# A Hough and Haar-wavelet network on eight cores: Hough sums and 3x3 convolution by 32x32 tiles of TensorE, the images in two halves, the fallback's flag read last

## The chip, the cores and the metric

The kernel runs as one program on the 8 cores of a Trainium2 chip. Each core computes the whole first block (its batch norms need all 8 images) and the second block for one image, its own. The metric is the device time in microseconds of the slowest core. Before the change it is 157.81 us, the median of 3 runs (156.75 to 158.38).

## The reference

```python
# block 0, on x (8, 128, 32, 32); vote is a 0/8 matrix (1024 pixels x 89*30 bins)
y = conv1x1(x, W_to, b_to)                              # 128 -> 32 channels
total = maximum(vote.sum(axis=0), 1.0)
ht = einsum('bcp,pq->bcq', relu(y), vote) / total       # Hough sums: 89 rho x 30 theta
z = conv(ht, W_filt 9x1 along rho) + b_filt
z = relu(batchnorm(z))                                  # statistics over all 8 images
iht = einsum('bcq,pq->bcp', relu(z), vote) / W          # back to pixels
h2 = conv3x3(concat([y, iht]), W_cat) + b_cat           # 64 -> 32 channels
x1 = batchnorm(x + conv1x1(h2, W_from, b_from))         # statistics over all 8 images
# block 1, on each image: Haar transform, 1x1 fusion, batch norm, relu; spatial gate by a
# 7x7 convolution of mean and max; channel gate by a small MLP; 1x1 projection, batch norm,
# relu; inverse Haar transform, + x1
```

## The kernel before

The 8 images with 32 channels each fill the 128 partitions twice: image b = 4g + j lies in half g (0 or 1) at partitions 32j to 32j+31. `bank[i]` are the eight PSUM banks of 512 columns. Every engine runs its own list of instructions in the written order; semaphores tie them together. Float32 products are recorded as two MATMULs each; float32r products, with operands split into a high and a low part, as one.

1. **Load and project.** SP (the sync engine, which issues loads) asks for the 8 images, then for the votes in 4 chunks of two halves (`raw`), then weights. `project_in` (L551) makes y; DVE makes relu(y) (`r_sb`, L1132), PE transposes it (L566), ACT and DVE copy it as `rT` high and low.
2. **Hough sums.** `hough(c)` (L590) multiplies both halves of images by chunk c of the votes, 128 products for the four chunks; `vote_totals` (L605) counts votes. ACT and DVE copy the sums to `ht`; `move` (L388) carries them by 16 DMAs to `htm`, whose partitions are (rho within its block of four, channel) instead of (image, channel). `ht_norm` (L343, on DVE and POOL) multiplies by 1/total, and ACT and DVE split the result into `ht4` high and low.
3. **3x3 convolution, y part.** It multiplies 96 rows (three row shifts times 32 channels) by 32 columns of weights. So `img_y` must hold y three times, shifted by a row: nine DMAs (`shift_y`, L337, SP and POOL) and three copies on ACT make it. `conv3` (L612) then issues, for each of 2 halves x 2 half images x 3 column shifts, four products that lie in four column groups of the array, one per image: 24 such groups for y and iht together, 12 each. `conv3_y(0)` and one step of `conv3_y(1)` stand ahead of the rho convolution in PE's list, the others at waits behind it.
4. **Rho convolution and statistics.** 9 products per image (L661), z to SBUF on ACT, its statistics on DVE, `zsum` and `zm2` aggregated by two small products (L672), then scale and shift (L1235).
5. **Back.** z is normalized (L963), transposed (L685), split into `zT` high and low (L858, L1241) and multiplied by the transposed votes `tiles` (L703), 96 products. `iht_to_pad` (L875) writes the result into `pad`.
6. **Looks.** The kernel uses only part of the votes and splits operands; that is exact only if the other votes are zero and the used ones have few mantissa bits. `look` and `look_at_piece` read them: 15 pieces of `rest`, ten on ACT (L886), five on DVE (L1246), in eight slots. POOL sums the findings over partitions (L509), DVE adds them up (L1262). PE, ACT and DVE load that flag (L328) and branch past a long fallback; on PE the branch stands between the last back product and the convolution of iht.
7. **3x3 convolution, iht part.** 24 DMAs (`shift`, L332) make `img_i`; they wait until the pieces that lie in its memory are looked at. Then `conv3_iht(t)` and `project_h2(t)` alternate for 4 quarters: h2 is split into high and low, and each image's 512 columns take three products with a 128x128 weight that is zero outside its image (L802, 48 products).
8. **v and its statistics.** 16 DVE operations (`v_tiles`, L1313) add x and sum, 16 ACT operations (L1043) square. Then scale and shift and x1 (L1347, L1060).
9. **Block 1** from L822 on to the two DMAs of `out`. `keep_clock` (L560) issues products whose result nobody reads.

## Time and profile before

| | |
|---|---|
| median of 3 runs | 157.81 us (156.75 to 158.38) |
| the profiled execution | 158.31 us |
| its span on the slowest core (core 1) | 156.5 us; the other cores 150.2 to 156.2 us |
| mean granted TensorE clock, core 1 | 0.912 of full |
| busy: PE, weight loads, DVE, ACT, POOL | 77%, 51%, 46%, 44%, 20% of the span |
| DMA | 29.38 MB in 9603 packets, of which 1893 are under 512 B |

The span runs from a core's first to its last instruction; 1.8 us of the profiled execution's time lie around it. Busy shares are averages over the nine stages, which have different limits.

### The profile page before, as it was taken

To read this page: it belongs to the slowest core of one execution; us is meant where nothing else is said; L and a number is where in the kernel's file an instruction comes from. 1 tells how busy PE (TensorE), PEld (TensorE's weight loads), DVE (VectorE), ACT (ScalarE), POOL (GpSimd) and SP (SyncE) were. 2 spreads that over 40 slices of the span, in tenths; PEclk is the share of its full clock that TensorE was granted. 3 is DMA by queue.
4 is the path that set the end of the run, shared out by engine and by line. 5 is a ranking of instruction groups with operands and counts; after the bars stand their busy time and mean duration, and the time that the engine had idled before them with its cause. 6 is when DMAs were issued, how large, how long until landed. Compare 5 with 4: busy or idle time off the path is not lost.

```text
span 156.5 us, 2015 instructions; the slowest of 8 cores (150.2 to 156.5 us)
## 1 busy us (share of the span) xinstructions
PE 120.8 (77%) x727; PEld 79.2 (51%) x727; DVE 72.3 (46%) x152; ACT 69.0 (44%) x131; POOL 31.9 (20%) x62
## 2 busy tenths in 40 slices
PE   0199999998059999989975889600999999999820
PEld 0012449997012499825854768400226538887610
DVE  0041569677005987752537361301017458932281
ACT  0030647599001278779416570301015579872140
POOL 6100005400004700000000040150523003047083
PEclk9999999999655999999997799995579999999995
DMA  4899999999989988899999989999930000000003
GB/s 29 249 336 293 338 332 325 224 219 214 214 209 211 226 220 352 181 227 223 217 332 350 336 257 213 241 239 214 253 85 8 0 0 0 0 6 0 0 0 134
DMA packets 9603, 29.38 MB, mean 188 GB/s; under 512 B 1893, under 2 KB 3277, under 8 KB 9229
## 3 DMA queue, kind: packets, MB, share of 16 engines
q1 hardware_dynamic: 8581, 26.28, 62.3%
q0 software_dynamic: 864, 2.79, 8.3%
q8 instruction: 8, 0.13, 0.4%
q10 hardware_dynamic: 144, 0.13, 0.2%
q14 instruction: 6, 0.05, 0.1%
HBM read 21.35 MB, written 0.52 MB: 140 GB/s over the span
## 4 chain that ended last, share of the span: by engine, by line
PE 44%; DMA 32%; SPq 6%; ACT 5%; issue 4%; POOL 4%; DVE 2%; POOLq 0%; ACTq 0%
PE bank L612 14%; DMA late_piece<-rest 12%; DMA img_y<-pad 10%; PE bank L661 8%; PE bank L802 8%; DMA X<-x 6%; PE bank L551 6%; DMA img_i<-pad 5%; PE bank L560 4%; SPq L332 4%; POOL img_y L337 2%; ACT late_piece L886 1%; SPq L414 1%; PE bank L822 1%; PE bank L837 1%
## 5 line engine op out<-in xcount | busy, mean ns | idle before, releaser
L703 PE MATMUL bank<-tiles,zT 120*128 120x512 f32 (+2 forms) x96 | 20.5, 372 | 1.2 <-DVE zT L1241 1.2
L612 PE MATMUL bank<-img_i,w 96*32 96x512 f32 x96 | 13.8, 728 | 9.1 <-issue 9.1
L703 PEld LDWEIGHTS bank<-tiles,zT 120*128 120x128 f32 x96 | 16.6, 201 | 5.1 <-DVE zT L1241 1.5
L612 PE MATMUL bank<-img_y,w 96*32 96x512 f32 x96 | 14.1, 724 | 6.3 <-DMA img_y<-pad 6.3
L551 PE MATMUL bank<-X,wto 128*32 128x512 f32 x32 | 12.6, 684 | 7.7 <-DMA X<-x 7.7
L590 PE MATMUL bank<-ring,rT 128*128 128x180 f32 (+4 forms) x128 | 14.8, 276 | 0.0
L590 PEld LDWEIGHTS bank<-ring,rT 128*128 128x128 f32 x128 | 14.5, 191 | 0.2 <-issue 0.2
L1043 ACT ACTIVATE devs<-X,small 128x512 f32<-128x512 f32 x16 | 11.4, 711 | 3.5 <-DVE X L1313 1.9
L612 PEld LDWEIGHTS bank<-img_i,w 96*32 96x32 f32 x96 | 3.5, 129 | 17.7 <-issue 17.7
L661 PEld LDWEIGHTS bank<-ht,w_rho_r 128*128 128x128 f32 x72 | 12.0, 188 | 0.9 <-issue 0.8
L1313 DVE SCALAR_TENSOR_TENSOR X<-bank,vec,X 128x512 f32<-128x512 f32 x16 | 11.2, 748 | 2.4 <-PE bank L802 2.4
L661 PE MATMUL bank<-ht,w_rho_r 128*128 128x360 f32 (+1 forms) x72 | 12.3, 331 | 0.0
L332 POOL DMA_DIRECT2D img_i<-pad x8 | 4.2, 528 | 39.8 <-ACT pad L875 39.8
L802 PE MATMUL bank<-h,wfrom_r 128*128 128x512 f32 x48 | 12.0, 401 | 0.0
L802 PEld LDWEIGHTS bank<-h,wfrom_r 128*128 128x128 f32 x48 | 8.8, 188 | 4.4 <-issue 2.5
L551 PEld LDWEIGHTS bank<-X,wto 128*32 128x32 f32 x32 | 2.9, 121 | 15.6 <-issue 12.6
L858 ACT ACTIVATE ht<-htm 128x360 fp32r<-128x360 f32 x8 | 3.9, 498 | 14.4 <-DVE htm L343 14.4
L612 PEld LDWEIGHTS bank<-img_y,w 96*32 96x32 f32 x96 | 3.2, 128 | 13.2 <-issue 13.2
L886 ACT ACTIVATE late_piece<-late_piece 128x1040 f32<-128x1040 f32 x8 | 8.5, 1066 | 2.9 <-DMA late_piece<-rest 2.9
L343 POOL TENSOR_TENSOR htm<-htm,total 128x360 f32<-128x360 f32 x4 | 4.9, 1238 | 19.9 <-DMA htm<-ht 19.9
L560 PE MATMUL bank<-h,wfrom_r 128*128 128x512 f32 x31 | 8.8, 413 | 0.0
L343 DVE TENSOR_TENSOR htm<-htm,total 128x360 f32<-128x360 f32 x4 | 3.5, 904 | 9.8 <-DMA htm<-ht 9.8
(163 smaller groups left out, 177.1 us busy)
## 6 DMA issues: line engine op xcount, KB each, us to landing
late_piece<-rest SPq DMA_DIRECT2D x11, 520.0 KB, 12.3
X<-x SPq DMA_DIRECT2D x8, 512.0 KB, 11.2
img_i<-pad SPq DMA_DIRECT2D x16, 136.0 KB, 7.2
back_piece<-rest SPq DMA_DIRECT2D x4, 520.0 KB, 15.3
tiles_in<-votet SPq DMA_DIRECT2D x1, 1920.0 KB, 13.3
img_y<-pad POOLq DMA_DIRECT2D x6, 272.0 KB, 10.3
raw<-votec SPq DMA_DIRECT2D x4, 360.0 KB, 15.4
htm<-ht SPq DMA_DIRECT2D x16, 90.0 KB, 4.1
```

Source lines behind the costliest of these rows:

```text
L332: return queue.dma_start(image[CW * dy:CW * dy + CW, J * g + j, :, :].rearrange("p r c -> p (r c)"), pad[CW * j:CW * j + CW, g, dy:dy + HH ...
L343: ops.tensor_tensor(htm[:, b, :], htm[:, b, :], total[:, 0:SEG], ALU.mult).then_inc(sem(done), 1)
L551: mm = nc.tensor.matmul(bank[2 * g + h][CW * j:CW * j + CW, :], wto[:, :], X[:, J * g + j, 512 * h:512 * h + 512], start=True, stop=True, ...
L560: nc.tensor.matmul(o, weights, data, start=True, stop=True)
L590: mm = nc.tensor.matmul(bank[o + g][:, cols[k]], rT[:, l, k, g, :], votes_of(ring, c, k), start=(k == 0 and l == 0), stop=(k == KP - 1 and ...
L612: mm = nc.tensor.matmul(bank[6 - 2 * g + h][CW * j:CW * j + CW, :], w3[:, part, dx, :], img[0:3 * CW, J * g + j, 16 * h:16 * h + 16, dx:dx ...
L661: mm = nc.tensor.matmul(bank[b % 4][:, c0:c0 + n], w_rho_r[:, wl, s, :], ht4[:, hl, b, ZSEG - n:ZSEG], start=first, stop=(s == 2 and hl == 1))
L703: mm = nc.tensor.matmul(bank[banks + r][:, a * BR * BC:b * BR * BC], zT[0:WROWS, g, n, l, t, :, :].rearrange("p j c -> p (j c)"), tiles[0: ...
L802: mm = nc.tensor.matmul(bank[i % 4][:, :], wfrom_r[:, wl, j, :], h2[:, hl, g, h, :], start=(n == 0), stop=(n == 2))
L886: nc.scalar.activation(pieces[SLOTS[i]][:, :], pieces[SLOTS[i]][:, :], ACT.Abs, accum_out=rest[:, NCH + i:NCH + i + 1]).then_inc(sem("rest ...
L1043: nc.scalar.activation(devs[:, i % 2, :], X[:, J * (t // 2) + j, 512 * (t % 2):512 * (t % 2) + 512], ACT.Square, bias=small[:, 20:21], acc ...
L1313: V.scalar_tensor_tensor(v, bank[i % 4][:, :], vec[:, V_BFROM:V_BFROM + 1], v, ALU.add, ALU.add, accum_out=vsum[:, i:i + 1]).then_inc(sem( ...
```

## The change

- **Order of loads.** Images 0 to 3, then all votes, `w_rho`, images 4 to 7, weights; then `tiles` and pieces.
- **Halves one after the other.** `hough(g, t)` makes chunk t of half g. Half 0 goes through Hough sums and rho convolution first; `project_in(1)` and the transposes of half 1 stand between its rho convolutions; then half 1.
- **Hough sums spread by TensorE.** `spread(g)` copies the sums from (image, channel) to (rho, channel) partitions with 16 products of a 32x32 identity block, 360 columns each, at 16 tile positions. `move` and its 16 DMAs go. `ht_norm` runs on DVE alone and reads PSUM.
- **3x3 convolution by 32x32 tiles.** `conv_step` makes one of the 9 taps for all 8 images: 16 products of 32 rows x 32 columns x 512, at 16 tile positions, straight from `pad` (y) or `pad_i` (iht). `img_y`, `img_i`, their 33 DMAs and three ACT copies go. The y taps stand as 1 behind the rho convolutions, 1 + 1 at the statistics, 1 behind them, 2 ahead of the first back product, 1 ahead of half 1's, 2 behind the last; the 9 iht taps follow.
- **h2 in plain float32.** h2 lies as (quarter, channel) per image; 16 products of 32 rows x 128 columns x 512, four at a time in four row groups, replace 48. v is made by 8 DVE operations of 1024 columns in two banks, and squared by 8 ACT operations. 3 `keep_clock` products stand at most of the waits for v, and 11 (before 20) behind the last.
- **Looks.** ACT looks at 7 pieces (L880), DVE at 8 in four pairs (L1153: one operation, maximum over two pieces read as integers). Three of ACT's and the last of DVE's pairs stand behind iht's copy to `pad_i`. A look at used votes reads them in two halves at once.
- **Flag last.** The flag is loaded and the branch taken after block 1 and, on ACT, after the DMA of `out`; the fallback repeats the tail.

```diff
-            for b in range(B):
+            for b in range(J):
                 sp.dma_start(X[:, b, :], ins["x"][b]).then_inc(sem(f"x_in{b}"), 16)
...
+            for b in range(J, B):
+                sp.dma_start(X[:, b, :], ins["x"][b]).then_inc(sem(f"x_in{b}"), 16)
...
+            def spread(g):
+                pe.wait_ge(sem("ht_act"), 2 * g + 2)
+                pe.wait_ge(sem("ht_dve"), 2 * g + 2)
+                for j in range(J):
+                    for t in range(RB):
+                        mm = nc.tensor.matmul(bank[HOUGH_BANKS[g][j]][CW * t:CW * t + CW, 0:SEG],
+                                              ident[CW * j:CW * j + CW, CW * j:CW * j + CW], ht[CW * j:CW * j + CW, t, :],
+                                              start=True, stop=True, tile_position=(CW * j, CW * t), skip_group_check=True)
+                    mm.then_inc(sem("spread_ps"), 1)
...
-            def conv3(part, img, g, h, dx):
-                for j in range(J):
-                    mm = nc.tensor.matmul(bank[6 - 2 * g + h][CW * j:CW * j + CW, :], w3[:, part, dx, :],
-                                          img[0:3 * CW, J * g + j, 16 * h:16 * h + 16, dx:dx + WW],
-                                          start=(part == 0 and dx == 0), stop=(part == 1 and dx == 2),
-                                          tile_position=(0, CW * j))
-                return mm
+            def conv_step(part, image, tap):
+                dy, dx = tap // 3, tap % 3
+                for q in range(NQT):
+                    g, h = q // 2, q % 2
+                    for j in range(J):
+                        mm = nc.tensor.matmul(bank[4 + j][CW * q:CW * q + CW, :], w3[CW * j:CW * j + CW, part, tap, :],
+                                              image[CW * j:CW * j + CW, g, HP * h + dy:HP * h + dy + HP, dx:dx + WW],
+                                              start=(part == 0 and tap == 0), stop=(part == 1 and tap == 8),
+                                              tile_position=(CW * j, CW * q), skip_group_check=True)
+                return mm
...
+                    for q in range(NQT):
+                        mm = nc.tensor.matmul(bank[o + q][:, :], wfrom[CW * q:CW * q + CW, :], h2[CW * q:CW * q + CW, j, :],
+                                              start=True, stop=True, tile_position=(CW * q, 0))
...
+            tail(0)
+
             flag = flag_of(pe)
             with pe.If(flag != 0):
```

The order of PE's list shows two of the places. Before, behind the last Hough product (names: `bank` a PSUM bank, `w_85` the 3x3 weights, `ht_55` the split `ht4`), PE's list reads:

```order
124 L590 MATMUL bank<-ring,rT 128x240
125 L612 MATMUL bank<-img_y,w_85 32x512 x28
126 L661 MATMUL bank<-ht_55,w_rho_r 128x420
127 L661 MATMUL bank<-ht_55,w_rho_r 128x360 x8
128 L661 MATMUL bank<-ht_55,w_rho_r 128x420
```

Now, behind the vote totals (L578), it reads (`psum` is any bank, `ht_52` the split `ht4`, L567 is `spread`, L520 `project_in`, L535 the transposes):

```order
69 L567 MATMUL psum<-ht,ident 32x360 x16
70 L529 MATMUL psum<-ones 128x256 x3
71 L597 MATMUL psum<-ht_52,w_rho_r 128x420
72 L597 MATMUL psum<-ht_52,w_rho_r 128x360 x8
73 L597 MATMUL psum<-ht_52,w_rho_r 128x420
74 L597 MATMUL psum<-ht_52,w_rho_r 128x360 x8
75 L520 MATMUL psum<-X,wto 32x512 x8
76 L597 MATMUL psum<-ht_52,w_rho_r 128x420
77 L597 MATMUL psum<-ht_52,w_rho_r 128x360 x8
78 L535 MATMUL psum<-ident,r_sb 128x128 x8
```

The convolution of y no longer stands ahead of the rho convolution, and the second half's projection and transposes moved between the first half's rho convolutions.

Between the last back product and block 1, PE's list read before (its numbers 217 to 362, ahead of these, are the flag, the branch and the fallback):

```order
363 L612 MATMUL bank<-img_i,w_85 32x512 x24
364 L802 MATMUL bank<-h_74,wfrom_r 128x512 x12
365 L612 MATMUL bank<-img_i,w_85 32x512 x12
366 L802 MATMUL bank<-h_74,wfrom_r 128x512 x12
367 L612 MATMUL bank<-img_i,w_85 32x512 x12
368 L802 MATMUL bank<-h_74,wfrom_r 128x512 x24
369 L560 MATMUL bank<-h_74,wfrom_r 128x512 x20
```

and reads now (L608 is `conv_step`, L738 the product with `wfrom`, L529 `keep_clock`):

```order
195 L608 MATMUL psum<-pad,w_95 32x512 x32
196 L608 MATMUL psum<-pad_i,w_95 32x512 x144
197 L738 MATMUL psum<-h_64,wfrom 128x512 x8
198 L529 MATMUL psum<-rT 128x512 x3
199 L738 MATMUL psum<-h_64,wfrom 128x512 x4
200 L529 MATMUL psum<-rT 128x512 x3
201 L738 MATMUL psum<-h_64,wfrom 128x512 x4
202 L529 MATMUL psum<-rT 128x512 x20
```

The 48 products of the iht part became 144 small ones, the 48 with `wfrom` became 16, and the flag's branch moved out of this place.

## Rows read from the trace of the kernel before

**Rows 1.** The page's part on the chain that ended last, by line

```profile
PE bank L612 14%; DMA late_piece<-rest 12%; DMA img_y<-pad 10%; PE bank L661 8%; PE bank L802 8%; DMA X<-x 6%; PE bank L551 6%; DMA img_i<-pad 5%; PE bank L560 4%; SPq L332 4%; POOL img_y L337 2%; ACT late_piece L886 1%; SPq L414 1%; PE bank L822 1%; PE bank L837 1%
```

**Rows 2.** That chain in order of time: start us, us, what

```profile
28.62 15.88 DMA img_y<-pad
...
44.74 8.98 PE bank L612 x56
53.72 12.28 PE bank L661 x72
...
105.36 3.92 issue
109.29 8.28 PE bank L612 x48
...
120.56 2.71 PE bank L612 x24
```

**Rows 3.** PE's timeline: start us, us, line, operands, count, idle before

```profile
17.24 4.39 PE L551 MATMUL bank<-X,wto 128*32 128x512 f32 x16
...
22.89 10.98 PE L590 MATMUL bank<-ring,rT 128*128 128x240 f32 x96
33.80 0.86 PE L605 MATMUL bank<-ring,ones_half 128*32 128x240 bf16 x32
...
73.56 3.99 PE L703 MATMUL bank<-tiles,zT 120*128 120x512 f32 x16
77.39 1.04 PE L685 MATMUL bank<-ident,z 128*120 128x128 f32 x8
...
90.72 9.48 PE L703 MATMUL bank<-tiles,zT 120*128 120x512 f32 x48 [1.21 <-DVE zT L1241]
...
139.26 1.96 PE L822 MATMUL bank<-X,fus 128*128 128x128 f32 x16
```

**Rows 4.** DVE's timeline, same columns

```profile
36.05 0.57 DVE L1170 STREAM_TRANSPOSE totalT<-bank 128x384 f32<-128x384 f32 x1
...
37.13 0.58 DVE L1173 STREAM_TRANSPOSE total<-tot_col 128x384 f32<-128x384 f32 x1
...
54.19 0.52 DVE L343 TENSOR_TENSOR htm<-htm,total 128x360 f32<-128x360 f32 x1
...
66.02 0.60 DVE L1212 BATCH_NORM_STATS2 zst<-bank 128x6 f32<-128x420 f32 x1 [0.26 <-PE bank L661]
...
70.20 0.22 DVE L1235 SCALAR_TENSOR_TENSOR small<-small,vec 128x1 f32<-128x1 f32 x1
...
134.10 0.75 DVE L1313 SCALAR_TENSOR_TENSOR X<-bank,vec,X 128x512 f32<-128x512 f32 x1
...
134.79 0.75 DVE L1313 SCALAR_TENSOR_TENSOR X<-bank,vec,X 128x512 f32<-128x512 f32 x1
```

**Rows 5.** ACT's timeline, same columns

```profile
30.64 0.78 ACT L858 ACTIVATE ring<-raw 128x690 fp32r<-128x690 f32 x1 [0.22 <-DMA raw<-votec]
...
67.23 1.06 ACT L886 ACTIVATE late_piece<-late_piece 128x1040 f32<-128x1040 f32 x1
...
135.65 0.71 ACT L1043 ACTIVATE devs<-X,small 128x512 f32<-128x512 f32 x1
...
138.02 0.82 ACT L1060 ACTIVATE X<-X,small 128x512 f32<-128x512 f32 x1 [0.68 <-DVE small L1344]
...
154.03 0.37 ACTq L1086 DMA_DIRECT2D out<-res  x1
```

**Rows 6.** The page's GB/s in 40 slices of 3.9 us, and its images' loads

```profile
GB/s 29 249 336 293 338 332 325 224 219 214 214 209 211 226 220 352 181 227 223 217 332 350 336 257 213 241 239 214 253 85 8 0 0 0 0 6 0 0 0 134
...
X<-x SPq DMA_DIRECT2D x8, 512.0 KB, 11.2
```

**Rows 7.** The table of stretches: PE busy (count), granted clock, DMA, GB/s

```profile
109.30:112.00 2.70, 2.70 (x16) 0.50 1.03 259
```

**Rows 8.** The flag's tile: PE's load of it, duration ns, start us

```profile
L328 PEldq TENSOR_LOAD <-inexact x1: 490/490/490, 100.8 to 100.8; - x1
```

More of the change, by code:

```diff
@@ new lines, in _ @@
+            for t in range(RB):
+                hough(0, t)
+            vote_totals()
+            spread(0)
+            warm_ones(WARM_SPREAD[0])
+            pe.wait_ge(sem("w_rho_r"), 2)
+            rho_conv(0)
+            rho_conv(1)
+            project_in(1, [(j, h) for h in range(2) for j in range(J)])
+            rho_conv(2)
+            pe.wait_ge(sem("ht_norm"), 2)
+            transposes_r(1)
+            rho_conv(3)
+            for t in range(RB):
+                hough(1, t)
@@ new lines, in _, with conv_y @@
+            spread(1)
+            pe.wait_ge(sem("z_sb"), 3)
+            warm_ones(WARM_SPREAD[1])
+            for b in range(J, B):
+                rho_conv(b)
+            y_steps = iter(range(9))
+            def conv_y(n):
+                for _ in range(n):
+                    conv_step(0, pad, next(y_steps))
+            pe.wait_ge(sem("w3_in"), 16)
+            pe.wait_ge(sem("ht_norm"), B)
+            conv_y(Y_FIRST)
+            for n, ready in enumerate(("zsum_ok", "zm2_ok")):
+                pe.wait_ge(sem("z_sb"), 6)
@@ L855, in _ @@
+                tail(1)
         @block.scalar
@@ L899, in _ @@
+            round_votes(*ROUND_ACT[0])
             rT_hi(0)
             rT_hi(1)
+            y_to_pad(0)
             y_to_pad(1)
-            round_votes(*ROUND_ACT[0])
+            round_votes(*ROUND_ACT[1])
+            ht_act(0, 0)
+            for c, half in ROUND_ACT[2:]:
+                round_votes(c, half)
+            ht_act(0, 2)
+            act.wait_ge(sem("w_rho_in"), 16)
+            copy(w_rho_r[:, 0, :, :], w_rho[:, :, :]).then_inc(sem("w_rho_r"), 1)
+            for b in range(3):
+                ht4_hi(b)
@@ L989, in _, with h2_act @@
-            act.wait_ge(sem("wfrom_in"), 16)
-            copy(wfrom_r[:, 0, :, :], wfrom[:, :, :]).then_inc(sem("wfrom_r"), 1)
+                look_at_pieces(BACK_LOOKS.count(m))
+            for i in range(3):
+                act.wait_ge(sem("iht_ps"), i + 1)
+                iht_to_pad(i, "iht_sb")
+            look_at_pieces(len(ACT_LOOKS) - LOOKS_STATS - len(BACK_LOOKS))
+            def h2_act(j, run):
+                act.wait_ge(sem("h2_ps"), due("h2_ps", 1, run))
+                nc.scalar.activation(h2[:, j, :], bank[4 + j][:, :], ACT.Identity,
+                                     bias=vec[:, V_BCAT:V_BCAT + 1]).then_inc(sem("h2_act"), 1)
@@ L1079, in _ @@
[L1079 to L1086 removed]
+                tail(1)
@@ new lines, in _ @@
+            ht_norm(0)
+            ht_norm(1)
+            ht4_lo(0)
+            ht_norm(2)
+            ht4_lo(1)
+            ht_norm(3)
+            ht4_lo(2)
+            ht4_lo(3)
+            relu_y(2)
+            relu_y(3)
+            z_stats(0)
+            rT_lo(2)
+            rT_lo(3)
+            for b in range(1, J):
+                z_stats(b)
+            ht_dve(1, 1)
+            ht_dve(1, 3)
+            ht_norm(J)
+            for b in range(J + 1, B):
+                ht_norm(b)
+                ht4_lo(b - 1)
@@ L1268, in _ @@
+            tail(0)
             any_chain = [0]
@@ L1421 @@
         w_any[j, :, :, j, :] = wfilt.transpose(1, 2, 0)
-    wfrom = np.zeros((J, CW, J, C), x.dtype)
-    for j in range(J):
-        wfrom[j, :, j, :] = f(L0_conv_W_from).T
     arrays = {
```

1022 lines of the change are left out of this document (470 added, 552 removed).

## The prediction

> **What bounds the kernel now.** I read first the chain of work that ended last, then the four engines' timelines along it, then granted clock and loads. The chain by line [rows 1] is not one engine's: the convolution's products (L612) lead with 14%, and DMAs (`rest`, `img_y`, `img_i`) follow. In order of time [rows 2] the reader sees where PE stands still: `img_y`'s DMAs are waited for until 44.7, then 9.0 us of y convolution delay the rho convolutions until 53.7; behind the last back product (90.72 + 9.48 = 100.2 [rows 3]) nothing runs on PE until 109.3. The clock is at 1.2 GHz there (granted 0.50 [rows 7]), so the first 24 iht products (48 records) take 8.3 us, where a later 12 (24 records) take 2.7 [rows 2]. So the kernel is bound by a chain in which PE works, but for long stretches on work that stands in the way, or waits for data being moved.
>
> **Unit costs.** One group of four float32 products in four column groups: 2.71/3 = 0.90 us [rows 2]. A Hough product: 10.98/96 = 0.114. An image's rho convolution: 12.28/8 = 1.53. Back products: from 73.56 to 100.20 are 26.6 us with waits; its two ends and a transposed block are in [rows 3]; the 96 products alone are 20.5 (the last 48 take 9.5, the first 16, 4.0; the 32 between I count with 7.1). A DVE operation of 360 columns takes 0.52; v's of 512 follow each other every 0.70 [rows 4].
>
> **The change as a schedule**, in us from the span's start; half 0 and half 1 are g.
> - *Half 0 to the first Hough product.* PE began half 1's projection at 17.24, right behind half 0's transposes [rows 3]; with a copy of 512 columns (0.75 like v's [rows 4]) Hough starts at 18.0. 64 products at 0.114: 25.3. Are the votes there? The last half chunk was taken at 30.64 [rows 5]; now 4 images of 512 KB less are ahead of it, 2.1 MB at 0.33 MB/us = 6.3 us [rows 6], so 24.3 at latest, and earlier since no `img_y` DMA mixes in; rounding 0.8. It nearly touches, I take 25.5.
> - *To the first rho convolution.* Vote totals 0.86 [rows 3] cover copies and spread. DVE's four operations on the totals took from 36.05 to 37.13 + 0.58 [rows 4], 1.7; then `ht_norm` 0.5 and ACT's copy 0.5: 25.5 + 0.9 + 1.7 + 1.0 = 29.1.
> - *Half 0's rho, half 1's y.* 4 x 1.53, projection now in two groups of four, 1.8 (was 4.39 [rows 3]), transposes 1.4: 9.3, at 38.4. Images 4 to 7 end at about 30 by their place in the loads, needed at 32.
> - *Half 1.* Hough 7.3, then sums out 0.5, first spread 0.5, norm 0.5, copy 0.5: 47.7. Rho 6.1: 53.8.
> - *Statistics.* Last statistics to scale and shift: from 66.02 to 70.42 [rows 4], 4.4: 58.2. Before: 70.4. **Gain 12.2.**
> - *Back.* Before 3.1 from there to the first back product; now one tap more, 0.9: 62.2. Products 20.5, two transposed blocks 2 x 1.0, one tap 0.9: 85.6. The looks stand in cover: three ACT looks (1.05 each [rows 5]) behind `zT` 1 lie under the first back products (4.0), two DVE pairs under the same; without it they cost up to 3. Loads: tiles 0 and pieces follow the images without a gap; 15.5 MB end with tiles 2 (images 4.2, votes 3.0, tiles 4.5, six pieces 3.2, weights), which at 0.33 MB/us is done by about 55, needed at 66. Before: 100.2. **Gain 14.6 so far**, of it 1.2 the wait for `zT` and more for late tiles.
> - *Convolution and v.* Two y taps (1.9) cover the copy to `pad_i`; nine iht taps. A tap is 16 products of 512 columns in 16 positions. No row has that. Below it can't fall under one group's streaming, 0.90. Above stand four groups of four, 3.6. Which is nearer? Vote totals stream 32 products with 32 weight loads in 0.86 [rows 3], 27 ns a pair; a tap is 32 such pairs (two records each), also 0.86. So issue and array meet at 0.9; I take 0.95: 8.6, at 96.1. The copy of h2 0.7, products with `wfrom` 0.9, releases 0.4: 98.1. A v operation of 1024 columns lies between 1.1 and 2 x 0.70 = 1.40; with one start and one accumulator read saved I estimate 1.25, eight 10.0: 108.1. PE's 0.9 per image pair and 3 `keep_clock` products (0.6) hide under 2.5. Before: 134.79 + 0.75 = 135.5. **Gain 27.4.**
> - *Rest.* The last square ended 136.46 (135.65 plus the read of its sum [rows 5]), 0.9 behind v; now of double size, 1.4: 109.5. From there to the end were 20.0; block 1's first products began at 139.26 [rows 3], behind 20 `keep_clock` products, though x1 was ready at 138.84 (138.02 + 0.82 [rows 5]); with 11 that 0.4 goes: 129.1.
> - *Flag.* PE's load of it took 0.49 at 100.8 [rows 8]; its next product came at 109.3, while the DMA it also waited for was there at 105.36 and 3.92 us are left as issue [rows 2]. That hole was in the chain and is gone. In its place ACT loads the flag and jumps behind its `out` DMA, issued 154.03 + 0.37 = 154.4 [rows 5], when 2.1 us of DMA landing remain: 0.5 for the load, as on PE, and a jump between 0 and 3.9, of which I take 3.0: 3.5 - 2.1 = 1.4 beyond the end, bounds 0 and 2.3. Span 130.5.
>
> **Sum.** 156.5 - 27.4 + 0.5 - 0.4 + 1.4 = 130.6 (rounding apart, the 130.5 above); with the 1.8 around the span 132.4, against 158.31 of the profiled execution. That stood 0.5 above the median 157.81, so 131.9: I predict **132.0 us**.
>
> A rule of the Trainium skill weighed at the tap: TensorE: Matmul & The Clock Gate, Part 3, measured speedup, states for K = 32 and N = 512 3.07 times for 4 tiles and 10.6 times for 16. By it a pack of 16 would cost (16/10.6)/(4/3.07) = 1.16 of a pack of 4, an estimate of 1.05 us here and 0.9 us more in the sum; no row before shows 16 tiles.
>
> **Rivals.**
> 1. *Issue-bound taps.* The burst of 27 ns a pair is only 32 pairs long and stands behind a Hough stream of 114 ns a product, during which instructions can pile up; a stretch of 288 pairs has no row. At double the interval, 54 ns, a tap is 1.73: nine iht taps +7.0, the five y taps in the back stage and ahead of iht +3.9, those at the statistics +3.1 less cover, about +14: 146. For it: no long row faster than 57 ns an instruction. Against: the burst shows no slowing.
> 2. *Half clock in the tail.* Around v PE now has 0.6 to 0.9 us work per 1.25; before it was busy throughout. Granted 0.50 followed 9 us of idle [rows 7]. Block 1's PE work in the chain (1.96 for the fusion [rows 3], the gate's products, the projection's, the keepers) doubles: +4.6: 136.6.
> 3. *Loads late.* If tiles or pieces stream at 0.21 MB/us (the level of slices 8 to 14 [rows 6]) and not 0.33, tiles 2 are done at 70 and not 55, and back waits; but those slices hold the small `htm` and image DMAs, which go. +4: 136.
> 4. *Slower than before.* Row groups don't run side by side, only the four column groups: a tap is 4 x 0.90 = 3.6. 14 taps +2.65 each = 37, the statistics' 4 taps +6, two spreads and `wfrom` +8, so about 180. Against: nothing in the trace before, which never uses row groups; for no change the tap would have to be about 0.95 + 26/17 = 2.5.
> 5. *More than forecast.* Gaps I carried over close too (copies, releases): 126.
>
> The skill's same page, Part 1 (the section on the 56 ns interval), speaks against the change: with hardware decode off, the sequencer spends about 62 ns per MATMUL. A tap's 32 would then take 2.0 us, near rival 1 and somewhat worse, an estimate of 19 us more; with decode on its floor is 25 ns and binds nothing. The burst of 27 ns a pair agrees with the latter.
>
> **How the numbers follow.** Forecast (128 to 136) 0.61; rival 1 0.12; rival 2 0.13; rival 3 0.05; rival 4 0.04; rival 5 0.05. The range 127.5 to 141 holds forecast, rivals 2 and 3 and leaves out 1, 4 and most of 5: 0.19. The unknown costs make it: v at 1.1 to 1.40 (-1.2, +1.2), the jump (-1.4, +0.9), a tap at 0.90 to 1.3 (-0.7, +4.6). This kernel's time can be told from no change to about 1%: faster by over 1% 0.95, within 1% 0.01, slower 0.04.
>
> **What would show it.** Right: scale and shift of z at about 58, last back product at 86, a tap at 0.9 to 1.05, v ending at 108, square's end to the end of the span 21. Wrong: MATMUL intervals of over 30 ns inside a tap (rival 1), granted clock under 1.00 behind v (rival 2), DVE's rounding of tiles waiting for a DMA (rival 3), PE idle between transposes and Hough for votes. Most of all it would be wrong if the chain at the end leads to ACT's jump or a queue, not to POOL's last operation.

## The result and the profile after

The changed kernel takes **133.12 us** (median of 4 runs, 132.65 to 133.74), against 157.28 us for the kernel before beside it (4 runs, 156.66 to 158.38): a ratio of 0.846, 95% interval 0.839 to 0.853. The forecast was 132.0 us. The profiled execution took 132.72 us, its span on the slowest core (core 3) is 130.9 us, where the forecast's sum had 130.5; the other cores have 128.9 to 130.4 us. All cores have a mean granted clock of 0.981 to 0.989 (before, 0.899 to 0.931). Every ratio compares only executions in the chip's usual state, while the medians take in all executions, of which some are slower by a few per cent with a lower clock on one die.

The page of after, the GB/s in slices of 3.3 us and the chain by engine, answers [rows 1, 6]:

```profile
GB/s 26 210 313 299 313 314 316 323 332 180 225 178 181 366 362 183 198 224 229 190 355 352 277 341 262 15 0 5 5 0 0 5 0 0 0 0 0 5 8 165
DMA packets 6485, 22.12 MB, mean 169 GB/s; under 512 B 1109, under 2 KB 1501, under 8 KB 6109
...
PE 55%; DMA 11%; DVE 9%; issue 7%; ACT 6%; SPq 6%; POOL 3%; POOLq 1%; DVEq 0%
```

Before, three DMA groups of [rows 1] (`rest`, `img_y`, `img_i`) held 27% of the chain and `X` 6%. Now DMAs have 11%, all of it the wait for the first votes; `rest` has no share of it. The line of GB/s also shows something not forecast, two troughs of 178 to 229, to which the section on the loads of tiles comes back.

PE's timeline of after (start us, us, line, operands, count, idle before), which answers [rows 3]:

```profile
16.41 4.70 PE L555 MATMUL psum<-ring,rT 128*128 128x240 f32 x36
...
25.41 0.88 PE L578 MATMUL psum<-ring,ones_half 128*32 128x240 bf16 x32
...
29.34 2.91 PE L597 MATMUL psum<-ht,w_rho_r 128*128 128x420 f32 x16 [0.73 <-ACT ht L848]
...
38.35 7.32 PE L555 MATMUL psum<-ring,rT 128*128 128x240 f32 x64
46.39 0.90 PE L567 MATMUL psum<-ht,ident 32*32 32x360 f32 x32 [0.72 <-DVE ht L1124]
...
48.38 6.29 PE L597 MATMUL psum<-ht,w_rho_r 128*128 128x420 f32 x36
...
61.54 2.35 PE L608 MATMUL psum<-pad,w 32*32 32x512 f32 x64
63.82 3.93 PE L684 MATMUL psum<-tiles_first,zT 120*128 120x512 f32 x16
...
80.21 5.61 PE L684 MATMUL psum<-tiles_later,zT 120*128 120x128 f32 x32
85.75 2.33 PE L608 MATMUL psum<-pad,w 32*32 32x512 f32 x62
...
87.72 9.91 PE L608 MATMUL psum<-pad_i,w 32*32 32x512 f32 x287
98.50 2.00 PE L738 MATMUL psum<-h,wfrom 32*128 32x512 f32 x16 [0.87 <-ACT h L971]
...
113.05 2.07 PE L754 MATMUL psum<-X,fus 128*128 128x128 f32 x16 [0.55 <-DVE X L1290]
```

There is no idle stretch over 0.9 us between 29.3 and 101 any more; the hole of 9 us behind the last back product [rows 2, 3] is gone. DVE's timeline of after, same columns, answers [rows 4]:

```profile
58.94 0.22 DVE L1227 SCALAR_TENSOR_TENSOR small<-small,vec 128x1 f32<-128x1 f32 x1
...
66.94 1.50 DVE L1143 CAST tiles_later<-tiles_later_in 120x2560 fp32r<-120x2560 f32 x1 [2.28 <-DMA tiles_later_in<-votet]
...
99.70 1.28 DVE L1268 SCALAR_TENSOR_TENSOR X<-psum,vec,X 128x1024 f32<-128x1024 f32 x1 [0.62 <-PE psum L738]
...
107.12 1.28 DVE L1268 SCALAR_TENSOR_TENSOR X<-psum,vec,X 128x1024 f32<-128x1024 f32 x1
...
108.32 1.28 DVE L1268 SCALAR_TENSOR_TENSOR X<-psum,vec,X 128x1024 f32<-128x1024 f32 x1
```

ACT's timeline of after, same columns, answers [rows 5]:

```profile
22.98 0.78 ACT L848 ACTIVATE ring<-raw 128x690 fp32r<-128x690 f32 x1 [0.49 <-DMA raw<-votec]
...
110.70 0.19 ACT L983 ACTIVATION_READ_ACCUMULATOR devs<-X,small 128x1 f32 x1
...
127.96 0.38 ACTq L1016 DMA_DIRECT2D out<-res  x1
```

The marks of the forecast, in us from the span's start, beside these rows:

| mark | before | forecast | after |
|---|---|---|---|
| votes' last half chunk taken | 30.64 | 24.3 at latest | 22.98 |
| Hough sums of half 0 end | - | 25.5 | 25.47 |
| first rho convolution | 53.7 | 29.1 | 29.34 |
| rho convolutions of half 1 begin | - | 47.7 | 48.38 |
| scale and shift of z | 70.4 | 58.2 | 59.16 |
| first back product | 73.56 | 62.2 | 63.82 |
| last back product ends | 100.2 | 85.6 | 85.8 |
| iht taps end | - | 96.1 | 97.63 |
| v begins, ends | -, 135.5 | 98.1, 108.1 | 99.70, 109.60 |
| last square | 136.46 | 109.5 | 110.89 |
| span's end | 156.5 | 130.5 | 130.9 |

The gain in the span, 25.6 us, is 11.3 at the statistics of z, 14.4 at the last back product and 25.9 at v's end; from the last square to the span's end both kernels take 20.0.

### The profile page after: what moved, and what is told of

It reads as the page before. It is cut to its first block, busy times and chain, and to the rows that moved or that the text cites. A ratio compares the mean times of both kernels' runs of the same rounds, so it can differ in the third digit from the quotient of the medians.

```text
span 130.9 us, 2813 instructions; the slowest of 8 cores (128.9 to 130.9 us)
## 1 busy us (share of the span) xinstructions
PE 112.7 (86%) x1177; PEld 77.6 (59%) x1177; DVE 64.3 (49%) x146; ACT 55.2 (42%) x101; POOL 18.4 (14%) x47
## 4 chain that ended last, share of the span: by engine, by line
PE 55%; DMA 11%; DVE 9%; issue 7%; ACT 6%; SPq 6%; POOL 3%; POOLq 1%; DVEq 0%
PE psum L684 14%; PE psum L608 14%; DMA raw<-votec 11%; PE psum L597 7%; PE psum L555 7%; SPq L407 4%; ACT devs L983 3%; PE psum L529 3%; PE psum L670 2%; PE psum L754 2%; PE psum L520 1%; PE psum L769 1%; SPq L411 1%; DVE zst L1138 1%; POOL lifted L373 1%
## 5 line engine op out<-in xcount | busy, mean ns | idle before, releaser
L555 PE MATMUL psum<-ring,rT 128*128 128x180 f32 (+4 forms) x128 | 15.6, 278 | 0.8 <-ACT ring L848 0.8
L555 PEld LDWEIGHTS psum<-ring,rT 128*128 128x128 f32 x128 | 14.9, 191 | 1.3 <-issue 1.1
L597 PE MATMUL psum<-ht,w_rho_r 128*128 128x360 f32 (+1 forms) x72 | 13.1, 334 | 0.8 <-ACT ht L848 0.7
L597 PEld LDWEIGHTS psum<-ht,w_rho_r 128*128 128x128 f32 x72 | 11.9, 188 | 2.4 <-issue 1.9
L529 PE MATMUL psum<-rT 128*128 128x512 f32 x37 | 11.5, 425 | 1.5 <-DVE X L1268 1.4
L684 PE MATMUL psum<-tiles_later,zT 120*128 120x512 f32 (+2 forms) x64 | 11.6, 335 | 0.0
L520 PE MATMUL psum<-X,wto 128*32 128x512 f32 x32 | 8.6, 597 | 2.6 <-DMA X<-x 2.6
L608 PE MATMUL psum<-pad,w 32*32 32x512 f32 x288 | 10.7, 602 | 0.1
L684 PEld LDWEIGHTS psum<-tiles_later,zT 120*128 120x128 f32 x64 | 9.8, 189 | 1.4
L608 PE MATMUL psum<-pad_i,w 32*32 32x512 f32 x288 | 10.1, 596 | 0.0
L1268 DVE SCALAR_TENSOR_TENSOR X<-psum,vec,X 128x1024 f32<-128x1024 f32 x8 | 9.8, 1280 | 0.6 <-PE psum L738 0.6
L529 PEld LDWEIGHTS psum<-rT 128*128 128x128 f32 x37 | 6.4, 189 | 6.1 <-DVE X L1268 4.5
L529 PE MATMUL psum<-ones 128*128 128x256 f32 (+1 forms) x20 | 7.8, 533 | 1.0 <-POOL ones L466 1.0
L608 PEld LDWEIGHTS psum<-pad_i,w 32*32 32x32 f32 x288 | 6.5, 103 | 3.0 <-issue 0.3
L880 ACT ACTIVATE image_piece<-image_piece 128x1040 f32<-128x1040 f32 x7 | 7.4, 1064 | 0.0
## 6 DMA issues: line engine op xcount, KB each, us to landing
tiles_first_in<-votet SPq DMA_DIRECT2D x1, 1920.0 KB, 19.8
tiles_later_in<-votet SPq DMA_DIRECT2D x1, 1200.0 KB, 20.8
```

What stands on the lines that cost most here:

```text
L520: mm = nc.tensor.matmul(bank[Y_BANKS[h]][CW * j:CW * j + CW, :], wto[:, :], X[:, J * g + j, 512 * h:512 * h + 512], start=True, stop=True, ...
L529: nc.tensor.matmul(o, weights, data, start=True, stop=True)
L555: mm = nc.tensor.matmul(bank[HOUGH_BANKS[g][t]][:, a * NTH:b * NTH], rT[:, l, k, g, :], votes_of(ring, t, k), start=(k == 0 and l == 0), s ...
L597: mm = nc.tensor.matmul(o[:, c0:c0 + n], w_rho_r[:, wl, s, :], ht4[:, hl, b, ZSEG - n:ZSEG], start=first, stop=(s == 2 and hl == 1))
L608: mm = nc.tensor.matmul(bank[4 + j][CW * q:CW * q + CW, :], w3[CW * j:CW * j + CW, part, tap, :], image[CW * j:CW * j + CW, g, HP * h + dy ...
L684: return nc.tensor.matmul(bank[banks + r][:, a * BR * BC:b * BR * BC], zT[0:WROWS, g, n, l, t, :, :].rearrange("p j c -> p (j c)"), tiles_ ...
```

## Experiments

Each kernel is one edit of the changed kernel, and one is an edit of the kernel before. They ran on three chips, where the kernel before had medians of 156.99, 158.1 and 157.52 us; ratios are to it. What an edit does is read from its ratio against 0.846, which is known to between 1 and 1.5%.

### What bounds a tap

**Half the columns of each iht product.** The other half of h2 goes without its iht part.

```diff
+                        n = HP // 2 if part else HP
-                        mm = nc.tensor.matmul(bank[4 + j][CW * q:CW * q + CW, :], w3[CW * j:CW * j + CW, part, tap, :],
-                                              image[CW * j:CW * j + CW, g, HP * h + dy:HP * h + dy + HP, dx:dx + WW],
+                        mm = nc.tensor.matmul(bank[4 + j][CW * q:CW * q + CW, 0:n * WW], w3[CW * j:CW * j + CW, part, tap, :],
+                                              image[CW * j:CW * j + CW, g, HP * h + dy:HP * h + dy + n, dx:dx + WW],
```

> The nine iht taps compute half of their columns (256 instead of 512 per product); the other half of h2 misses its iht part, and half of the products' columns are left out. In the changed kernel eleven taps took 11.82 us, 1.07 each, where four column groups alone took 0.90. Theory A (the array streams: sixteen tiles share it, a tap's length goes with its columns): a tap falls to about 0.55 to 0.6, the nine taps from 9.7 to 5.2, time 133.1 - 4.5 = about 128.6. Theory B (the sequencer feeds 32 pairs of weight load and product at 33 ns each, whatever their columns): a tap stays at 1.0 to 1.07 and the time within 1 us of 133.1. In between, the tap would be the larger of a floor (0.86 by the vote totals' 27 ns a pair) and the stream: about 0.86, time 131.2.

Measured: 129.75 us, ratio 0.825 (0.813 to 0.837). PE's timeline of this run:

```profile
87.32 4.19 PE L609 MATMUL psum<-pad_i,w 32*32 32x256 f32 x193
91.77 2.11 PE L609 MATMUL psum<-pad_i,w 32*32 32x256 f32 x94 [0.26 <-issue]
```

193 records in 4.19 us are 21.7 ns each, 0.70 us for the 32 of a tap. A full tap has 34 ns a record (9.91/287), 1.10 us by this row and 1.075 by the chain's 11.82 us for 11 taps. So records can come at 22 ns, and a full tap doesn't wait for its records to be issued. Nor does half the stream take half the time: it takes 0.65 of it. Whether 22 ns is as fast as records can come, or half a stream (0.45) with something on top as a full one has, isn't told apart.

**The order of the tiles**: row groups outside, column groups inside.

```diff
-                for q in range(NQT):
-                    g, h = q // 2, q % 2
-                    for j in range(J):
+                for j in range(J):
+                    for q in range(NQT):
+                        g, h = q // 2, q % 2
```

> A tap's 16 products are issued with the row group outside and the column group inside (four neighbours share rows), instead of the reverse. All is computed. Theory A (all 16 tiles run side by side, order of issue doesn't matter): 1.07 us a tap, 133.1 us. Theory B (a weight load runs beside products only where the row groups differ, so neighbours in the same rows wait for each other): a tap of 1.4 to 1.8, 18 taps of which about 16 are on the path, +5 to +12: 138 to 145 us.

Measured: 133.04 us, ratio 0.846 (0.838 to 0.855), and in PE's timeline the same 9.91 us:

```profile
88.39 9.91 PE L608 MATMUL psum<-pad_i,w 32*32 32x512 f32 x287
```

**Half the tile positions**: the iht part with column groups 0 and 1 alone, which leaves out the iht part for half of the images' rows.

```diff
-                for q in range(NQT):
+                for q in range(2 if part else NQT):
```

> Each iht tap makes only its first 8 products (column groups 0 and 1, 512 columns each) and leaves half the images' rows without the iht part. A full tap took 1.075 us, one with all 16 products at half the columns 0.73 to 0.75. Theory A: a tile position is bound by its own stream and weight load, four row groups and four column groups side by side, so that half the positions take as long: 0.90 to 1.07 a tap, the time stays at 132 to 133. Theory B: what is shared is the issue or the row groups' feed, so that half the products take half the time: 0.45 to 0.60 a tap, nine taps 4.3 to 5.6 less: 128 to 129 us.

Measured: 131.11 us, ratio 0.834 (0.823 to 0.845). PE's timeline of this run:

```profile
87.13 8.19 PE L608 MATMUL psum<-pad_i,w 32*32 32x512 f32 x143
```

Half the products take 8.19 of 9.91 us, 0.91 us a tap, which is the 0.90 of one group before [rows 2] whose products stream 512 columns. By the ratio the time fell by about 2 us where theory A had 0 to 1, and the trace has 1.7 of it. In kind theory A holds: a position's own stream sets 0.9, and 8 positions cost this as 4 did. The second eight positions come at 0.19 a tap together. What these 0.19 are (16 streams at once, or records that come at 34 ns and not 22) isn't told apart.

### Where the flag stands

**The flag ahead of the iht taps**, where the kernel before had it. The fallback lacks its repeated tail here; it isn't taken.

```diff
-            for tap in range(9):
-                mm = conv_step(1, pad_i, tap)
...
-            tail(0)
...
             flag = flag_of(pe)
             with pe.If(flag != 0):
...
-                tail(1)
+                pass
...
+            for tap in range(9):
+                mm = conv_step(1, pad_i, tap)
...
+            tail(0)
```

> The flag is loaded and the branch taken where the kernel before had it: ahead of the iht taps on PE, and ahead of h2 and v on ACT and DVE. Its fallback, which isn't taken, lacks the repeated tail. Looks end at 89.2 in the changed kernel, POOL's sum over partitions at 90.0, DVE's at about 90.6; PE's load of the flag then takes 0.5. Theory A (the wait and the jump both cost): the iht taps begin at 91.1 + 3 to 4 for the jump instead of at 87.7, so +6.5 to +7.5, plus 1 to 3 for half clock after the idle time, minus 0.5 at the end: about 141, with a hole in PE of 6 to 8 us. Theory B (the jump is fetched while PE waits and costs nothing; only the looks' end counts): taps at 91.2, +3.4: 136.5.

Measured: 143.66 us, ratio 0.906 (0.893 to 0.919), by the ratios some 9 us over the changed kernel, and near theory A, which had 8. PE's timeline, DVE's sum of the findings, and the table of stretches of this run (PE busy and count, PEld, DVE, ACT, POOL, granted clock, DMA, GB/s):

```profile
88.20 2.35 PE L608 MATMUL psum<-pad,w 32*32 32x512 f32 x64
97.00 7.53 PE L608 MATMUL psum<-pad_i,w 32*32 32x512 f32 x182 [6.45 <-issue]
...
92.52 0.17 DVE L1312 TENSOR_REDUCE inexact<-inexact 128x1 f32<-128x15 f32 x1 [2.36 <-POOL inexact L492]
```

```profile
91.00:98.00 7.00, 0.99 (x32) 0.48 (x33) 0.17 (x1) 0.70 (x2) 0.56 (x1) 0.65 0.02 5
98.00:102.00 4.00, 4.00 (x116) 2.12 (x98) 0.00 (x0) 0.00 (x0) 1.88 (x5) 0.75 0.02 4
```

PE stands still for 6.45 us. DVE's sum of the findings was there at 92.69, so the last 4.3 us are the load and the jump; and the granted clock is 0.65 and 0.75 up to 102, so that the taps take longer too. The kernel before had this wait in the same place, in the 9 us of [rows 2].

**No flag and no fallback.**

```diff
-            flag = flag_of(pe)
-            with pe.If(flag != 0):
+            if False:
...
```

> Neither flag nor fallback: PE, ACT and DVE end behind block 1, all else is as in the changed kernel. The prediction gave 1.4 us to ACT's load and jump behind the last DMA. By the trace, the span ends 2.56 us behind ACT's issue of out, where before it ended 2.1 behind: 0.5. Theory A: 0.5 us less, 132.6. Theory B (the jump is longer than the landing by 1.4): 131.7. Theory C (the DMA's landing ends last in any case): no change, 133.1.

Measured: 132.23 us, ratio 0.839 (0.828 to 0.849), which can't be told from the changed kernel's. ACT's timeline of this run, whose span is 133.0 us; of it only what lies behind the last issue is read, where PE's clock plays no part:

```profile
130.54 0.37 ACTq L1015 DMA_DIRECT2D out<-res  x1
```

From the end of this issue to the span's end are 2.07 us, in the changed kernel 130.9 - 128.34 = 2.56. So by the traces the flag at the end costs 0.5 us, less than the ratios can tell; the rest of it lies beside the landing of `out`.

### The order of the loads

**All 8 images ahead of the votes.**

```diff
-            for b in range(J):
+            for b in range(B):
                 sp.dma_start(X[:, b, :], ins["x"][b]).then_inc(sem(f"x_in{b}"), 16)
...
-            for b in range(J, B):
-                sp.dma_start(X[:, b, :], ins["x"][b]).then_inc(sem(f"x_in{b}"), 16)
```

> One part of the change undone: SP asks for all eight images ahead of the votes, as before the change. In the changed kernel the last half chunk of votes is taken at 22.98, and the prediction put the order of loads at 2.1 MB / 0.33 MB/us = 6.3 us for the votes. Theory A (votes bound the first half's Hough sums): last chunk taken at about 28.5 to 29.3, the rho convolutions begin 6 us later, and all behind: 139. Theory B (other things, the projection and the transposes of half 0, bound the start; votes only just): the delay is half of it, 136. Theory C (the second half's projection, which now has its images early, gives it back): 134.

Measured: 144.49 us, ratio 0.914 (0.906 to 0.922), 11 us and not 6 over the changed kernel. PE's timeline, two lines of ACT's and a stretch of this run:

```profile
23.66 14.01 PE L552 MATMUL psum<-ring,rT 128*128 128x240 f32 x64 [5.80 <-ACT rT L845]
...
42.16 3.03 PE L594 MATMUL psum<-ht,w_rho_r 128*128 128x420 f32 x16
...
22.32 0.80 ACT L845 ACTIVATE ring<-raw 128x720 fp32r<-128x720 f32 x1 [12.24 <-DMA raw<-votec]
...
29.20 1.64 ACT L845 ACTIVATE ring<-raw 128x780 fp32r<-128x780 f32 x2 [0.58 <-DMA raw<-votec]
```

```profile
30.00:38.00 8.00, 8.00 (x48) 7.74 (x51) 3.36 (x8) 1.72 (x4) 0.00 (x0) 0.50 0.27 69
```

ACT's list has the first rounding of votes ahead of the copy of `rT`, so half 0's transposes waited with the votes, PE stood idle 5.8 us, and the 64 Hough products then ran at granted 0.50, 1.2 GHz: 14.0 us against 9.1. It began with the wait; was the rest the clock, or late votes? The next run tells.

**The same with the idle time filled**: 15 `keep_clock` products in place of 1 ahead of the Hough sums.

```diff
-WARM_START, WARM_RT, WARM_SPREAD, WARM_V, WARM_NORM, WARM_L1 = 4, 1, (3, 2), 3, 11, (1, 1, 3, 2, 4)
+WARM_START, WARM_RT, WARM_SPREAD, WARM_V, WARM_NORM, WARM_L1 = 4, 15, (3, 2), 3, 11, (1, 1, 3, 2, 4)
```

> All 8 images ahead of the votes, as in the run before of that order, but with 15 `keep_clock` products of 256 columns (before 1) between half 0's transposes and its Hough sums, where PE stood idle for 5.8 us. Theory A: that run's 11.4 us over the changed kernel are two things, the wait for the votes (about 6) and a granted clock of 0.50 after it, under which the 64 Hough products took 14.0 us against 9.1. With the idle stretch filled the clock stays at 1.00, the Hough sums end about 1.5 us behind the last rounded votes (30), at 31.5, and the first rho convolution begins at 35.4 against 42.2: 133.1 + 6.1 = 139 us. Theory B: the Hough sums were slow because votes and their rounding came late, whatever the clock: rho begins at 42 again, 144.5 us.

Measured: 142.29 us, ratio 0.900 (0.887 to 0.914). PE's timeline of this run, on core 4:

```profile
22.44 4.42 PE L552 MATMUL psum<-ring,rT 128*128 128x240 f32 x36
27.47 4.04 PE L552 MATMUL psum<-ring,rT 128*128 128x150 f32 x28 [0.61 <-ACT ring L845]
...
35.37 3.24 PE L594 MATMUL psum<-ht,w_rho_r 128*128 128x420 f32 x18 [0.74 <-ACT ht L845]
...
71.32 1.05 PE L605 MATMUL psum<-pad,w 32*32 32x512 f32 x5 [1.66 <-issue]
72.30 5.53 PE L681 MATMUL psum<-tiles_first,zT 120*128 120x512 f32 x16
```

Up to the rho convolution theory A is borne out: begun at 35.37, expected 35.4, and 42.16 without the keepers. So 6.0 us of the shift are the wait. The 6.8 us between the two runs compare core 4 with core 3, where the last votes were taken 1.0 us later (29.20 against 28.16); on one and the same core the two runs differ by 4.3 to 6.9 us, most of it the clock, under which the 64 Hough products took 14.0 us. The whole time followed less than expected, 142.3 and not 139, and by the ratios only 2 us came back: behind the statistics there is a hole of 0.85 to 1.66 us at the same record on all eight cores, for which the profile names no releaser, and on the slowest core the clock fell behind it (granted 0.68 from 74 to 78 us). Why this hole came isn't settled.

### The loads of tiles

In the changed kernel DVE waited 2.28 us for the third part of `tiles`, taken at 66.94, with GB/s at 178 to 229 in the slices in which tiles are loaded.

**Loads of at most 1024 columns**, 4 KB a row, in place of 10 to 16 KB. DVE's wait counts the added loads.

```diff
-                sp.dma_start(tiles_of(0, a, b), ins["votet"][:, a:b]).then_inc(sem(f"tiles_in{n}"), 16)
+                for o in range(a, b, 1024):
+                    e = min(o + 1024, b)
+                    sp.dma_start(tiles_of(0, o, e), ins["votet"][:, o:e]).then_inc(sem(f"tiles_in{n}"), 16)
...
```

> The transposed votes are loaded by DMAs of 1024 columns each (4 KB per partition) in place of one DMA per window (16, 11 and 10 KB per partition): 4 + 3 + 3 DMAs for 3, same bytes. In the changed kernel GB/s falls to 180 to 225 in the slices in which these loads run, and is 350 to 366 where the pieces' 4 KB packets run alone; tiles 2 is taken at 66.9 where 55 was predicted. Theory A (large packets are slow): the low slices go up to 330 to 350, tiles 2 lands by 57 to 59, DVE's wait of 2.3 us ahead of its rounding goes, and the time is the same within 0.5 us, since PE does not wait for that rounding. Theory B (120 of 128 partitions load some engines twice): no change of the rate. Theory C (tiles bound more than the chain shows): 1 to 2 us faster.

Measured: 134.33 us (132.78 to 135.36) against 158.1, no gain over the changed kernel. The slices of its page, and DVE's timeline, where the wait is gone:

```profile
GB/s 30 170 323 298 317 322 296 311 326 234 255 244 360 342 114 238 245 237 294 395 237 283 226 326 98 5 0 5 5 0 0 5 0 0 0 0 0 5 7 164
```

```profile
65.68 1.49 DVE L1145 CAST tiles_later<-tiles_later_in 120x2560 fp32r<-120x2560 f32 x1
```

Slices 9 to 11 and 15 to 17 (the first slice is 0), in which these loads run, are at 234 to 255, against 178 to 229 with one load a part. The 360 and 342 behind them aren't theirs but the pieces' of `rest`, which have 128 rows and came at 362 and 366 in the changed kernel too.

**Tiles with 128 rows and not 120**, the added rows zero, one execution alone. The load's target takes in all 128 rows.

```diff
-        "votet": votet,
+        "votet": np.concatenate([votet, np.zeros((128 - WROWS, votet.shape[1]), x.dtype)], axis=0),
...
```

> The transposed votes get 8 rows of zeros, so each window's DMA covers 128 partitions, with packets of 16, 11 and 10 KB as in the changed kernel. Theory A (large packets are slow): the slices stay at 180 to 225 GB/s, tiles 2 taken at 67 to 68. Theory B (120 rows divide badly over 16 DMA engines): 330 GB/s and tiles 2 at 57 to 59.

Measured: 135.08 us. The slices of its page, and the first part's load there and in the changed kernel (KB, us to landing):

```profile
GB/s 25 205 313 265 313 318 310 327 352 331 303 311 291 262 11 196 404 237 250 282 268 142 308 299 211 5 0 5 0 5 0 5 0 0 0 0 0 5 7 162
...
tiles_first_in<-votet SPq DMA_DIRECT2D x1, 2048.0 KB, 13.8
...
tiles_first_in<-votet SPq DMA_DIRECT2D x1, 1920.0 KB, 19.8
```

At the same 16 KB a row, 128 rows come at 303 to 352 GB/s where 120 came at 178 to 225, and the first part lands in 13.8 us and not 19.8, the third in 10.9 and not 20.8. So in this one execution, and it is a large difference, the number of rows makes most of the trough; shorter rows make a small part of it good. Neither makes the kernel faster, since `tiles` isn't what PE waits for.
**The same split in the kernel before.**

```diff
-                sp.dma_start(tiles_in[0:WROWS, a:b], ins["votet"][:, a:b]).then_inc(sem(f"tiles_in{n}"), 16)
+                for o in range(a, b, 1024):
+                    e = min(o + 1024, b)
+                    sp.dma_start(tiles_in[0:WROWS, o:e], ins["votet"][:, o:e]).then_inc(sem(f"tiles_in{n}"), 16)
...
```

> The kernel before, with its three loads of the transposed votes cut into loads of at most 1024 columns (4 KB a partition). In the changed kernel that raised the rate of slices 9 to 18 from 180 to 229 GB/s to 234 to 360 and took DVE's wait away, with no gain. Theory A: in the kernel before, DVE's rounding of tiles waited 4.9 us in two places for these loads and PE stood idle 2.9 us at 81 to 84 for them, so that this cut gives 2 to 3 us of the change's gain without any of the rest: 154.5 to 155.5 against 157.5. Theory B: the loads are late there because they are asked for late or because pieces stand ahead of them; the rate is not what counts, 157 to 158.

Measured: 155.23 us, ratio 0.987 (0.975 to 0.999), 2.1 us less, though the interval allows anything from 0.2 to 3.9. DVE's timeline of this run, where the same operation stood at 80.58 before, behind 4.25 us of waiting, then PE's here and in the kernel before:

```profile
77.34 1.50 DVE L1191 CAST tiles<-tiles_in 120x2560 fp32r<-120x2560 f32 x1 [2.25 <-DMA tiles_in<-votet]
...
81.87 2.94 PE L705 MATMUL bank<-tiles,zT 120*128 120x512 f32 x16
...
84.10 1.68 PE L685 MATMUL bank<-ident,z 128*120 128x128 f32 x8 [2.92 <-DVE zT L1241]
85.43 4.09 PE L703 MATMUL bank<-tiles,zT 120*128 120x512 f32 x16
```

So the late tiles cost the kernel before about 2 us, and that is part of what the change gained in the back stage, where PE no longer waits for them. It was paid twice, as a wait of 2.92 us, and as 16 products that took 4.09 us behind it and 2.94 without it.

### v and the clock behind it

**No `keep_clock` products around v** (26 left out).

```diff
-WARM_START, WARM_RT, WARM_SPREAD, WARM_V, WARM_NORM, WARM_L1 = 4, 1, (3, 2), 3, 11, (1, 1, 3, 2, 4)
+WARM_START, WARM_RT, WARM_SPREAD, WARM_V, WARM_NORM, WARM_L1 = 4, 1, (3, 2), 0, 0, (1, 1, 3, 2, 4)
```

> The 26 products around v whose result nobody reads are left out (3 at each of five waits and 11 behind the last); all else is computed. PE is then idle from about 106 to 112.4. Theory A (rival 2's mechanism: without work the granted clock falls to 1.2 GHz): 0.50 shows from about 108 on, block 1's first products take 3.6 us in place of 2.07 and those of the gate 3.4 in place of 1.74, in all +3 to +5: 136 to 138. Theory B (x's normalization and not PE's clock sets block 1, and the clock comes back at once): +0 to +1.

Measured: 135.38 us, ratio 0.860 (0.851 to 0.870), 2.3 us more. Stretches of this run (columns as above), and PE's products of the fusion, 3.75 us against 2.07:

```profile
107.00:110.00 3.00, 0.04 (x3) 0.00 (x0) 2.96 (x7) 3.00 (x7) 0.00 (x0) 0.50 0.00 0
110.00:118.00 8.00, 4.63 (x21) 4.56 (x22) 2.13 (x11) 4.70 (x9) 4.27 (x3) 0.50 0.01 2
118.00:123.00 5.00, 4.30 (x20) 3.17 (x19) 1.51 (x6) 0.77 (x4) 0.53 (x1) 0.89 0.00 0
```

```profile
113.37 3.75 PE L754 MATMUL psum<-X,fus 128*128 128x128 f32 x16 [6.33 <-DVE X L1290]
```

**v in 16 operations of 512 columns.**

```diff
-                    V.scalar_tensor_tensor(v, psum[:, o:o + 2, :], vec[:, V_BFROM:V_BFROM + 1], v,
-                                           ALU.add, ALU.add, accum_out=vsum[:, i:i + 1]).then_inc(sem("v_sb"), 1)
+                    for h in range(2):
+                        V.scalar_tensor_tensor(v[:, h, :], psum[:, o + h, :], vec[:, V_BFROM:V_BFROM + 1], v[:, h, :],
+                                               ALU.add, ALU.add, accum_out=vsum[:, 2 * i + h:2 * i + h + 1]).then_inc(sem("v_sb"), 1)
...
```

> v in 16 DVE operations of 512 columns and one bank each, as before the change, in place of 8 of 1024 columns; everything else as changed. Theory A: what the larger operation saves is one start and one read of the sum each: 16 x 0.70 = 11.2 us against 8 x 1.205 = 9.64, so +1.6: 134.7 us. Theory B: DVE's operations of 512 columns were bound by PE before, and now run faster, or the wait for the last square covers them: 133.1, no change.

Measured: 134.70 us, ratio 0.853 (0.839 to 0.866): 1.1 us more by the ratio, inside both intervals. The trace is clearer: the 16 operations follow each other every 0.67 us and v lasts from 100.34 to 111.35, 11.0 us, where the 8 take from 99.70 to 109.60, 9.9. So the larger operations give 1.1 us; the 0.70 of [rows 4] was a little too long for it.

## Why the prediction was right, and where it wasn't

**The schedule up to the rho convolutions held.** Votes at 22.98, Hough's end at 25.47 and the rho convolution at 29.34 lie within 0.3 us of the forecast or ahead of it. The run with all images first shows what hung on the order of the loads: 6 us of wait, and then some 5 us of half clock up to the rho convolution, a second price which the forecast didn't name, since it had no idle stretch there to fear.

**Statistics and first back product, 1.6 us late.** 0.7 came between half 1's Hough sums and its rho convolutions: sums out, spread and norm took 2.7 us and I had 2.0. Another 0.7 came at the first back product: the two y taps ahead of it, for which I added one tap, 0.9, to the old path, last 2.28 us and end after the high part of `zT` is ready (61.8). The back stage gave it back: 63.82 to 85.8 are 22.0 us and not 23.4. The term that was too large is the 7.1 for the middle 32 products. They now take 3.01 and 2.94 us, together 1.1 less, since in the kernel before the second half of them took 4.09, behind a wait and with a granted clock of 0.75 from 84 to 90.7 us. A cost at a lower clock had been carried over.

**A tap: the term that was mis-sized.** "I take 0.95"; it is 1.075. The reasoning that issue and array meet at 0.9 looked at the right two things: records can come at 22 ns, 0.70 a tap, and a position's stream takes 0.90. The mistake was that all 16 together cost more than the larger of the two. For the two y taps and nine of iht the chain has 11.8 us, 1.4 more than at 0.95. The 27 ns a pair of the vote totals was an honest burst, but of 240 columns in four groups; it says nothing about 16 streams of 512. The estimate by the Trainium skill (TensorE: Matmul & The Clock Gate, Part 3, measured speedup), 1.05 us, was nearer than mine; the trace's 1.075 agrees with it within 3%.

**h2, v and the last square** held: 2.1 us (2.0), 9.9 (10.0, each operation 1.205 and not 1.25, with a small one for the shift between) and 1.3 (1.4).

**The flag.** "a jump between 0 and 3.9, of which I take 3.0": the early flag shows load and jump at 4.3 us on PE, yet at the end the whole costs 0.5 us, not 1.4. The step that failed is the sum 3.5 - 2.1: the `out` DMA's landing and its bookkeeping cover more of the jump than I reckoned, or ACT's jump is shorter than PE's; the runs don't tell these apart.

**Loads late: the step that failed outright.** "tiles 2 ... done by about 55" was wrong: SP asks for the second and third part of `tiles` only behind the last Hough product, at 45.7, and they take 20.8 us to land, until 66.9. That is rival 3's mechanism, at almost its figure (0.18 to 0.23 MB/us). Against it I had said that the small `htm` and image DMAs made the low slices 8 to 14 of [rows 6]. That can hold only for the slices up to 45 us, since there the kernel before asked for its first tiles:

```profile
45.20 0.64 SPq L419 DMA_DIRECT2D tiles_in<-votet  x1
```

Slices 12 to 14 (47 to 59 us) were loads of `tiles` already, and what I overlooked is that these are slow by themselves, by the run above for the most part because of their 120 rows. With 128 rows the third part lands 10.9 us behind its request, which from 45.7 is 56.6, near the forecast's 55. It cost nothing, since the products that need this part begin at 72.49; rival 3's price of 4 us was read as if the wait would reach PE. There were 4 us of slack.

**The rivals.** 1, issue-bound taps: its price, 54 ns a record, is out. The records of a full tap come every 34 ns, which is over the 30 that the prediction had set as the sign of it, but with short streams they come every 22, so the issue isn't what spaces them. The prediction's floor of 25 ns, from the Trainium skill (TensorE: Matmul & The Clock Gate, Part 1, the section on the 56 ns interval), is undercut by the 21.7 ns measured with short streams, and the measurement decides. 2, half clock behind v: real as a mechanism, 2.3 us and not 4.6, since the clock is back in the stretch from 118, and held off by the keepers, at granted 1.00 all through. 4, no overlap of row groups: out; a tap at 1.075 us and not 3.6 leaves no room for it. 3, late loads: real, at no cost. 5: no.

**Sum.** The errors are +1.6 (first back product), -1.4 (back stage), +1.3 (taps), +0.1 (h2), -0.1 (v), -0.1 (last square), -0.1 (block 1), -0.9 (flag): +0.4, 130.9 against 130.5. The forecast is nearer than its steps were, as three errors of over a microsecond partly cancelled. That part of its nearness is luck. Two of its other signs were missed by a little as well: a tap at 0.9 to 1.05, and 21 us from the last square to the end, which are 20.0.

## What to carry to other kernels

Follow the chain of waits in order of time and ask of every piece of work on it whether the next step needs it. Of the 24 us gained, undoing the order of the loads takes back 11 and undoing the flag's place 9, each with what the clock adds. The Hough sums spread by TensorE, the convolution by tiles and the new place of its y part weren't undone one by one; that they gain is read from the marks in both traces and isn't shown by a run of its own. When PE is made to wait, price the clock along with the wait: behind 5.8 us of idle time the next products lost some 5 us more, of which 2 came back in the whole time once the idle time was filled. And measure packed small products in the form in which they will run: here the larger of two floors was too low by some 0.2 us a tap.
